# A Mamba-2 layer between two feed-forward layers: the state product behind the out-projection tile, the group products ahead of x's projection in step 6 of 8

## The diff under test

The state product goes behind the out tile, the group products go from the middle of one step to the front of the next.

The state product of step k moves from behind z's projection to the end of the step, behind the B or C projection and the out-projection tile. The group products move from behind the transpose of x in step 5 of each eight (counted from 0) to the very front of step 6, ahead of x's projection. ScalarE's copy of btok goes to the front of its step too. VectorE's mask of gram goes ahead of decay_c, directly behind the accumulation, and the mask of the exponentials ahead of the carry. The ring of banks is numbered in the new order, so every bank's predecessor around the group products is another one.

```diff
@@ gram_in
-            return [n] if q == 5 and n < NG else []
+            return [n] if q == 6 and n < NG else []
@@ the ring's order
-            for banked in (made[:first] + [(what, n) for n in gram_in(k) for what in ("gram", "btok")]
-                           + made[first:] + [("out", it) for it in out_tiles(k)]):
+            grams = [(what, n) for n in gram_in(k) for what in ("gram", "btok")]
+            if k >= 0:
+                made, grams = grams + made, []
+            for banked in made[:first] + grams + made[first:] + [("out", it) for it in out_tiles(k)]:
@@ TensorE
                 for k in range(STEPS):
+                    for n in gram_in(k):
+                        gram(n)
                     if 0 < k < K - 1:
                         project(("x", k + 1))
                     if 1 <= k <= K:
                         outputs(k - 1)
                     if k < K:
                         arguments(k)
                         turn_x(k)
-                    for n in gram_in(k):
-                        gram(n)
                     if k + 1 < K:
                         project(("z", k + 1))
-                    if k < K:
-                        states(k)
                     for unit in bc_units(k):
                         project(unit)
                     for i, t in out_tiles(k):
                         project_out(i, t)
+                    if k < K:
+                        states(k)
@@ ScalarE
                     ahead = units_of(k + 1)
+                    for n in gram_in(k):
+                        copy_btok(n)
...
                     if k < K:
                         exponent(k)
-                    for n in gram_in(k):
-                        copy_btok(n)
@@ VectorE
                         accumulate(i, t)
+                    for n in gram_in(k):
+                        mask_gram(n)
                     if k < K:
                         decay_c(k)
                     if k + 1 < K:
                         conv(("x", k + 1))
                     if k < K:
                         scale_x(k)
-                    for n in gram_in(k):
-                        mask_gram(n)
                     if 1 <= k <= K:
                         gate(k - 1)
                     if k < K:
+                        mask_em(k)
                         carry(k)
-                        mask_em(k)
```

## What the kernel has to compute

```python
x = L0_attn_a_data                                        # (2, 512, 512) fp32
x = x + masked_linear(layernorm(x))
x = x + ffn(layernorm(x))                                 # dequantized weights
x = x + L0_attn_b_ref(layernorm(x), ...)                  # the stage of the change
x = x + ffn(layernorm(x))

# L0_attn_b_ref: H = 128 heads of P = 64, G = 8 groups, N = 128, chunks of CS = 128
proj = hidden_states @ in_proj_w.T                        # gate (z), x, B, C, dt
hBC = silu(causal_depthwise_conv(x | B | C, 4 taps) + conv_b)
dt = softplus(dt + dt_bias); A_dt = -exp(A_log) * dt; x_dt = x * dt
A_cumsum = cumsum(A_dt within a chunk)
Lmat = exp(segment_sum(A_dt))
Gm = einsum('bclhn,bcshn->bclsh', C, B)                   # per group: "gram"
Y_diag = einsum(Gm * Lmat, x_dt)
states = einsum('bclhn,bclhp->bchpn', B * exp(A_last - A_cumsum), x_dt)
states = recurrence of the chunks' states                 # "carry"
Y_off = einsum(C, states) * exp(A_cumsum)
y = Y_diag + Y_off + D
out = (rmsnorm(y) * norm_w * silu(gate)) @ out_proj_w.T
```

## The kernel as it stood

| | |
|---|---|
| time, median of 3 runs | 2247.79 us (2245.4 to 2248.91) |
| the profiled execution | 2245.92 us, span 2244.2 us, mean granted clock 0.982 |
| TensorE matmul busy | 2123.8 us, 95% of the span |
| VectorE, ScalarE, GpSimd busy | 1645.7, 1389.9, 891.8 us |
| projections (L847) | 3456 matmuls, 850.0 us |
| out-projection (L929) | 1536 matmuls, 383.0 us |
| mask of the exponentials (L1233) | 128 times, mean 1217 ns |

### One profiled run, no edit

How to read it: one execution, slowest core, us unless ns; L and a number is a source line. 1 busy time by engine, 2 the same in 40 slices (tenths; PEclk the granted TensorE clock), 3 DMA queues, 4 the chain that set the end, 5 groups by cost and what they waited for, 6 DMA issues and landing times. The chain is left out here.

```text
span 2244.2 us, 37403 instructions
## 1 busy us (share of the span) xinstructions
PE 2123.8 (95%) x13374; PEld 1739.7 (78%) x13374; DVE 1645.7 (73%) x2683; ACT 1389.9 (62%) x1872; POOL 891.8 (40%) x637
## 2 busy tenths in 40 slices
PE   5999977899999999999999999999999999959999
PEld 4788865787887878787888888787887878748887
DVE  8655466778787787878787777778787877755554
ACT  2222236777777777777777777777787777622221
POOL 2222123454444445453444445454444444342221
PEclk9999988999999999999999999999999999979999
DMA  4434313333333333333333323333333333323441
GB/s 164 143 128 150 103 63 104 105 98 102 100 101 102 106 95 103 100 97 103 100 104 99 107 96 112 91 107 96 96 107 96 107 96 108 121 92 134 168 134 73
DMA packets 128564, 241.89 MB, mean 108 GB/s; under 512 B 13968, under 2 KB 48528, under 8 KB 128144
## 3 DMA queue, kind: packets, MB, share of 16 engines
q1 hardware_dynamic: 128400, 239.73, 33.3%
HBM read 234.17 MB, written 5.51 MB: 107 GB/s over the span
## 5 line engine op out<-in xcount | busy, mean ns | idle before, releaser
L847 PE MATMUL ring<-m_lnt,w_sb 128*128 128x512 f32 x3456 | 850.0, 395 | 17.7 <-DVE xc L1171 17.7
L847 PEld LDWEIGHTS ring<-m_lnt,w_sb 128*128 128x128 f32 x3456 | 638.6, 189 | 148.4 <-DVE xc L1171 21.4
L1350 POOL TENSOR_TENSOR w_sb<-w_raw,w_sb 128x512 fp32r<-128x512 f32 x288 | 420.0, 1463 | 338.2 <-ACT w_sb L1025 337.4
L1171 DVE SCALAR_TENSOR_TENSOR xc<-ring,cw,xc 128x511 f32<-128x511 f32 (+2 forms) x384 | 287.2, 748 | 183.8 <-ACT xc L1037 174.7
L929 PE MATMUL ring<-wo,ygs 128*128 128x512 f32 x1536 | 383.0, 398 | 2.5 <-POOL wo L1355 2.5
L1365 POOL TENSOR_TENSOR ysq<-ysq,y 128x512 f32<-128x512 f32 x126 | 163.6, 1298 | 542.9 <-ACT y L1069 542.9
L929 PEld LDWEIGHTS ring<-wo,ygs 128*128 128x128 f32 x1536 | 282.5, 189 | 60.6 <-issue 3.1
L1025 ACT ACTIVATE w_sb<-w_raw 128x512 fp32r<-128x512 f32 x288 | 177.4, 622 | 33.4 <-DMA w_raw<-w_in 33.3
L910 PE MATMUL yt<-em,x_dt 128*64 128x128 f32 x2048 | 183.6, 279 | 1.4 <-DVE em L1233 1.4
L1037 ACT ACTIVATE xc<-ring,cb,cw 128x512 f32<-128x512 f32 x128 | 99.2, 775 | 137.4 <-PE ring L847 137.4
L1063 ACT ACTIVATE arg<-arg 128x1024 f32<-128x1024 f32 x128 | 129.0, 1008 | 69.2 <-PE arg L873 69.2
(11 more groups left out here) (176 smaller groups left out, 3081.4 us busy)
## 6 DMA issues: line engine op xcount, KB each, us to landing
w_raw<-w_in SPq DMA_DIRECT2D x288, 256.0 KB, 4.3
ce<-e_t SPq DMA_DIRECT2D x128, 384.0 KB, 4.2
wo_raw<-w_out SPq DMA_DIRECT2D x128, 256.0 KB, 4.5
f_gu_q<-gu_w SPq DMA_DIRECT2D x28, 512.0 KB, 5.2
f_gu_zr<-gu_z SPq DMA_DIRECT2D x28, 512.0 KB, 6.8
f_gu_sr<-gu_s SPq DMA_DIRECT2D x28, 512.0 KB, 8.0
f_dn_q<-dn_w SPq DMA_DIRECT2D x28, 256.0 KB, 7.1
f_dn_zr<-dn_z SPq DMA_DIRECT2D x28, 256.0 KB, 7.8
```

The costliest lines, as they stand in the source:

```text
L847: mm = nc.tensor.matmul(dst[:], w_sb[:, u % WR, wp, k * P:(k + 1) * P], lnt[:, xp, k, b * S:(b + 1) * S], start=(i == 0), stop=(i == 3 * K ...
L1171: nc.vector.scalar_tensor_tensor(out=dst[:, d:S], in0=src[:, 0:S - d], scalar=cw[:, tile, j:j + 1], in1=dst[:, d:S], op0=ALU.mult, op1=ALU ...
L1350: nc.gpsimd.tensor_tensor(w_sb[:, u % WR, 1], w_raw[:, u % NR], w_sb[:, u % WR, 0].bitcast(F32), ALU.subtract).then_inc(w_lo, 1)
```

## Forecast, written ahead of the run

The prediction took TensorE, 98% busy, to bound the steps. It summed -29 us of removed waits and +22 us of new wait, less a few us for a crowded VectorE, to about -4 us: 2244 us, between 2234 and 2255.

## Measured

New time over old: 1.0053, so slower.

| | before | after |
|---|---|---|
| median of 6 runs | 2246.86 us (2244.93 to 2248.91) | 2258.03 us (2256.68 to 2261.75) |
| profiled execution, its span | 2245.92, 2244.2 us | 2260.23, 2258.5 us |

The ratio is 1.0053 (95% interval 1.004 to 1.0066): the change makes the kernel 0.5%, or 11.2 us, slower. The two profiled executions lie 14.3 us apart, of which 3.0 us lie ahead of the steps: the first outputs start at 370.8 us instead of 367.8, in a part that the change doesn't touch.

The account below looks back on a forecast made before the run.

Parts of the forecast that it names:

- the term of -29 us: TensorE, each group of eight steps: waits for scaled x (14.7 us) and x's convolution (14.3 us) both go, giving 29.0 us.
- z's projection needs no wait in the new order: Behind the group products: z's projection takes gram's bank, masked long before, so its 14.3 us of waits in 15 go.
- x's projection behind the group products waits 1.3 to 1.6 us for the accumulation: Step 6 of each eight: x's projection needs the out tile's bank, accumulated late; a new wait 15 times, 22 us.
- Plain steps keep their length: Plain steps: state product ends about 2.9 us later, about 1.7 us delay remains against 1.80 us; almost no VectorE slack.
- The way to a slower kernel: VectorE late at the carry or slowed by GpSimd: 1 us more per group, 15 us, 2258 us; slower had chance 0.17.
- the bare terms: The whole stage: -29 us for removed waits and +22 us for the new one, before the crowded VectorE allowance.
- a crowded VectorE: VectorE across the steps, with next to no slack: a few us taken off the gain in the sum.

## Review

### Why the prediction was wrong

The prediction was 2244 us, about 4 us faster (range 2234 to 2255); the median went from 2246.86 to 2258.03 us.

**The main cause.** The change took away two waits of TensorE in each group of eight steps, for the state product's input and for x's convolution, but put TensorE's next uses of PSUM banks in front of readers that were just as late: ScalarE's silu of z, which holds x's projection in the step behind C's projection and the transpose of B ("btok") in the step with the group products, and, within 0.1 us of it there, VectorE's accumulation of the out tile.

That the reader was late already before can be read from the C step, counted from the start of its outputs: the silu of z that frees x's bank ended at 11.9 to 12.2 us in the changed kernel, and at 11.9 to 12.1 in 12 of the 14 groups before, while TensorE, if nothing holds it, starts x's projection at 11.27 us. Before, the wait for the state product's input had kept TensorE away until 12.6.

The C step and the step with the group products (gram step) together went from 2.02 to 2.56 us of lost time a group, 7.6 us in 14 groups. The other 3.8 us were lost at the ends of the stage: 2.1 in the last steps, where the later state product holds the outputs, and 1.7 net in group 0, where a wait for GpSimd's out-projection weight (2.9 us), one for the silu of z (2.4 us) and a projection at a lower clock outweigh the 3.0 us that its C step gained. That sums to the 11.45 us by which the stage grew.

With the silu of z moved ahead of y's high part and the square on ScalarE (in two steps of eight), and the accumulation ahead of the carry on VectorE, the same change took 2223.11 us, 34.9 us less, and both kinds of bank waits were gone (0.2 us left from 400 to 1900 us). The silu's move alone gave 2273.04 us, the accumulation's alone 2256.32.

Point by point:

- *The waits for the state product's input and for x's convolution go, and 29 us come back.* The waits went (all but 1.2 us). That was right of the waits, and wrong as a gain: this is the step that failed, the term of -29 us. In the C step the wait for VectorE's scaled x (1.2 us of step length where it occurred) gave way to one at x's bank (0.5 us idle, 0.7 to 0.8 of step length), since the silu of z stands on ScalarE behind the high part of y, and that behind VectorE's gate. The wait for a late engine had also held TensorE back for what comes behind it; without it TensorE met the same lateness at the next reader. Of the 14.2 us that the C steps of 14 groups had lost, only 3.5 came back. With the silu of z alone moved ahead the same was seen once more: the 0.7 us went from the C step, and the gram step, where the wait for the accumulation grew to 2.6 us, took 1.2 us more (in seven groups another 1.4 at a lower clock).
- *z's projection needs no wait in the new order, as gram is masked long before.* Right: no wait stands at z's bank.
- *x's projection behind the group products waits 1.3 to 1.6 us for the accumulation, 22 us in all.* The mechanism is there, and its time was near: the accumulation ended 2.64 us behind the state product's end, where 2.5 had been worked out. But the prediction followed only x's bank, and not btok's, whose predecessor is the z bank of the step before. The wait measured 27.0 us in 15, 1.80 each, put down to ScalarE. In 14 groups the gram step lost 11.1 us more than before, where the prediction's terms give about 6. With the group products alone moved, where the state product and carry stay early, btok still waited 1.07 us.
- *Plain steps keep their length.* Right: 11.49 us in both.
- *Nothing is lost at the ends of the stage.* It wasn't written down, but the sum had no term for it. Group 0 lost 1.7 us and the last seven steps 2.1. In the last steps no x projection stands between the state product and the outputs, and two of them wait 1.60 and 2.10 us for the carry. Why the wait for the out-projection weight stands in group 0 is open.
- *The way to a slower kernel: VectorE without slack, 1 us more a group, 2258 us.* The time was met, in part by luck. VectorE was late, but what TensorE met first was ScalarE behind it. Against the bare terms the added cost was about 1.1 us a group (0.77 in the C step, and 1.80 instead of 1.45 in the gram step) and 3.8 us at the ends, together 19 us, of which the sum had set aside about 3 for a crowded VectorE. It had been given a chance of 0.17.

The parts were also run alone. With only the state product moved, the kernel took 2256.2 us against 2246.68 of before on that chip, with only the group products moved 2250.84. Most of the loss is the state product's. In the run with the state product alone the convolution's wait, which the group products' move was there to undo, grew from 14.3 to 22.6 us.

What stays open is the size of each reader's share in the changed kernel at the front of the gram step. They end 0.06 us apart, so each alone would hold TensorE about as long.

### What to carry to other kernels

When an instruction moves, list every bank and buffer that it and its new neighbours take, and for each the last reader's place in its own engine's order, ScalarE's too; the reader that is late today may not be the one that shows as a wait. A wait taken away is worth its length only up to the next late reader on the same chain, so price the wait behind it first. Where two readers end together, an edit to one looks worthless or harmful (nothing clear of the spread, and 15 us more, here), and only both together show what the place is worth (35 us less).

### What the runs showed of the hardware

- **VectorE and GpSimd in each other's way.** In the kernel before, the product of C with the decays (ce, line 1225) took 0.94 us in some steps and 1.94 in others. From 400 to 1950 us all 19 of the long ones (over 1.2 us) began while GpSimd was at work, and 97 of the 105 short ones did not. In the second place shown here VectorE had begun first, and GpSimd's operation was the long one. From the C steps of two groups of the kernel before:

```profile
806.63 1.27 POOL L1350 TENSOR_TENSOR w_sb<-w_raw,w_sb 128x512 fp32r<-128x512 f32 x1 [0.93 <-ACT w_sb L1025]
806.77 1.94 DVE L1225 TENSOR_TENSOR ce<-ce,bc 128x768 f32<-128x768 f32 x1
```

```profile
1210.34 0.94 DVE L1225 TENSOR_TENSOR ce<-ce,bc 128x768 f32<-128x768 f32 x1
1210.42 2.02 POOL L1350 TENSOR_TENSOR w_sb<-w_raw,w_sb 128x512 fp32r<-128x512 f32 x1 [1.14 <-ACT w_sb L1025]
```

  In the first group the state product waited 0.91 us and the C step took 15.37 us, in the second it waited for nothing and the step took 14.2. So a lead of 0.14 us for GpSimd went with 1.2 us of TensorE's time; that it caused them was not tried by a run of its own. The late silu of z goes with it too: it ended 10.7 us behind the start of the outputs in the two groups before with the short ce, and 11.9 to 12.1 in the other twelve; in the changed kernel ce took 1.58 us or more in the C steps of all 14 groups. The Trainium skill, "SBUF — State Buffer", section "SBUF: two separate sides", says that the two engines hold a shared pair of ports for a whole instruction, against VectorE where it has two inputs in SBUF. The traces agree: the accumulation, which has one input in PSUM, took a mean of 0.679 us before and 0.680 after (500 to 1900 us), while ce went from 1.120 to 1.438 us. With the silu of z alone moved ahead, one accumulation took 0.67 us at 839.34, inside an operation of GpSimd that ran from 839.01 to 840.54.
- **Behind a short idle time the granted clock was at half in 7 of 14 like places.** With the silu of z alone moved ahead, TensorE stood idle for about 2.6 us in front of each gram step's x projection. In 7 of 14 groups the granted clock was at its lower level (1.2 instead of 2.4 GHz) right behind, and that step took 17.2 to 17.5 us instead of 15.9, 10 us in all. One of them, by stretches (length, busy time of PE, PEld, DVE, ACT and POOL, then the granted clock, the DMA share and GB/s):

```profile
840.00:844.30 4.30, 4.23 (x12) 3.15 (x12) 2.59 (x3) 0.00 (x0) 1.78 (x2) 0.66 0.00 0
844.30:848.00 3.70, 3.70 (x47) 3.17 (x47) 2.67 (x5) 2.83 (x4) 1.27 (x1) 1.00 0.12 40
```

  In the changed kernel, with 1.8 us of wait at the same place, the clock stayed at its upper level in groups 1 to 14; in group 0, behind 2.4 us of wait, x's projection took 4.54 us, and the mean granted clock from 430 to 435 us was 0.70.
